# Second front of a two-layer transformer kernel: eight weight pieces preloaded, left-out half steps, three one-hot places, another order of the last chain

### Which function is being tuned?

```python
def _L1_moe(xf, gate_w, w1, w2, w3):            # 2048 tokens of 512
    top_w, top_i = top_k(softmax(xf @ gate_w.T), 6)
    # tokens sorted by expert, at most 512 per expert
    h = silu(einsum('ecd,edi->eci', xb, w1)) * einsum('ecd,edi->eci', xb, w3)
    ob = einsum('eci,eid->ecd', h, w2)           # inner width 352
    y = zeros((T, D)).at[t_s].add(ob[buf_idx] * w_s[:, None])
    return y
...
    shared = silu(xf @ sw1) * (xf @ sw3) @ sw2   # inner width 2 * 352
x = x + _L0_ffn_ref(_L0_cond_ref(x, fside, fside, ...), ...)
x = x + _L1_ffn_ref(_L1_cond_ref(x, fside, fside, ...), ...)
```

### What does the change do?

Eight weight pieces of layer 1 (27 to 34, the two shared experts) are on the chip before the front starts: six in `AHEAD`, two in `ST`. Their low halves are all made by VectorE, in one go ahead of the first sum; GpSimd makes those of pieces 35 to 50. The shared experts lie in places 4 and 5 of the weight buffers, where they lay in 0 and 1. The shared blocks begin a half step earlier (half step 3), with no block in half steps 14, 22, 30 and 32. The one-hots have three places, and their matmuls stand two half steps behind them, where it was one. At the end three blocks (29 to 31) stand between the last one-hots, where there were two, and `r_wts` comes later.

```diff
@@ -84,8 +84,8 @@
             out.append((0, e, c * 1024, 1024, e * 3072 + c * 1024, "pool" if 3 <= len(out) < 15 or len(out) % 2 else "dve"))
     for m, e in enumerate([32, 33] + list(range(32))):
         for c in range(4):
-            pool = c % 2 == 1 if m < 2 else m < SLOTS1
-            out.append((1, e, c * 1088, 1088, (m % SLOTS1) * 4352 + c * 1088, "pool" if pool else "dve"))
+            pool = 2 <= m < SLOTS1
+            out.append((1, e, c * 1088, 1088, (m + 4) % SLOTS1 * 4352 + c * 1088, "pool" if pool else "dve"))
     return out
 
 
@@ -94,12 +94,14 @@
 
 
 
-AHEAD = (17, 18, 19, 20, 29, 30)
+
+AHEAD = (17, 18, 19, 20, 27, 28, 29, 30, 33, 34)
+AHEAD_AT = (18432, 21504, 0, 24576, 3072)
 RING = [k for k in range(len(PIECES)) if k not in AHEAD]
 
 
 def place1(e):
-    return ((e + 2 if e < 32 else e - 32) % SLOTS1) * 4352
+    return (e % SLOTS1 if e < 32 else e - 32 + 4) * 4352
 
 
 def low_count(k):
@@ -419,23 +421,26 @@
             yield "h_low", n - 2
         if 1 <= j:
             yield "down", n - 3
-        if j == 20:
+        if j in (20, 22, 24, 26):
+            yield "w_load", 27 + (j - 20) // 2
+        if j == 28:
             yield from loads(2, 51)
-        if j in (22, 24):
-            yield "w_load", 29 + (j - 22) // 2
+        if j in (36, 38):
+            yield "w_load", 33 + (j - 36) // 2
     while half[0] < 64:
         yield from next_half()
         yield from after_half()
     yield from turn_made()
     for i in range(4):
         yield "y_load", i
-    yield from splits(2)
     for i in range(2):
         yield "pick", i
-    yield from loads(2, 51)
-    yield from splits(2)
+    yield from splits(8)
     yield "x_sum", 0
     yield "f_tanh", NT
+
+
+    BLOCK_AT = dict(zip([k for k in range(3, 36) if k not in (14, 22, 30, 32)], range(32)))
 
     def shared(b, what):
 
@@ -458,9 +463,10 @@
             yield "k_back", s + 8
         for h in (0, 1):
             slot = 2 * s + h
-            b = slot - 4 if slot < 32 else {33: 28, 35: 29}.get(slot, -9)
+            b = BLOCK_AT.get(slot, -9)
             yield from shared(b, "gu_pe")
-            yield from shared(b - 1, "h_turn")
+            if b >= 0:
+                yield from shared(b - 1, "h_turn")
             yield from shared(b, "gu")
             if h == 1 and s % 4 == 1 and s > 1:
                 yield "r_pos", 4 + s // 4 - 1
@@ -468,9 +474,10 @@
             elif h == 1 and 1 <= s <= NT:
                 yield "logit", f - 1
             for g in range(3):
-                if 0 <= slot - 1 - 2 * (4 * g + 6) < 6:
-                    yield "hot_pe", 6 * g + slot - 1 - 2 * (4 * g + 6)
-            yield from shared(b - 2, "down")
+                if 0 <= slot - 2 - 2 * (4 * g + 6) < 6:
+                    yield "hot_pe", 6 * g + slot - 2 - 2 * (4 * g + 6)
+            if b >= 0:
+                yield from shared(b - 2, "down")
             if h == 1 and s % 4 == 1 and 1 < s <= NT:
                 yield "logit", f - 1
             if h == 0 and 4 <= s + 2 < NT:
@@ -491,29 +498,39 @@
                     yield "r_place", g
                 if g < 3 and 0 <= slot - 2 * (4 * g + 6) < 6:
                     yield "hot", 6 * g + slot - 2 * (4 * g + 6)
-        yield from weights(2 if s < 4 else 1, 51)
-    yield "r_wts", 7
+        if 1 <= s < 15:
+            yield from splits(2 if s in (5, 9) else 1)
+        yield from loads(2, 51)
+
     yield "r_place", 3
-
-    for q in range(18, 21):
-        yield "hot", q
+    yield from shared(29, "gu_pe")
+    yield from shared(28, "h_turn")
+    yield from shared(29, "gu")
+    yield from shared(27, "down")
+    yield "hot", 18
+    yield "hot", 19
     yield from shared(30, "gu_pe")
     yield from shared(29, "h_turn")
+    yield "hot_pe", 18
+    yield "hot", 20
     yield from shared(30, "gu")
+    yield "hot_pe", 19
     yield from shared(28, "down")
-    for q in range(21, 24):
-        yield "hot", q
+    yield "hot", 21
+    yield "hot_pe", 20
+    yield "hot", 22
     yield from shared(31, "gu_pe")
-    for q in range(18, 21):
-        yield "hot_pe", q
     yield from shared(30, "h_turn")
-    yield from shared(29, "down")
-    for q in range(21, 24):
-        yield "hot_pe", q
+    yield "hot_pe", 21
+    yield "hot", 23
+    yield "hot_pe", 22
+    yield "hot_pe", 23
     yield "table1", 0
     for j in range(3):
         yield "gather", R1 + j
     yield from shared(31, "gu")
+    yield "r_wts", 7
+    yield from shared(29, "down")
     yield from shared(31, "h_turn")
     yield from shared(30, "down")
     yield from shared(31, "down")
@@ -663,13 +680,11 @@
         wk0 = sb("wk0", [P, NT, 2])
         sl0 = sb("sl0", [P, 2 * NT], U32)
 
-        def pair(ap):
-            return ap.rearrange("p (a r n) -> p a r n", a=2, r=4)
-
 
         A0 = RT[0][:, :, :].rearrange("p q c -> p (q c)").bitcast(F16).rearrange("p (n c) -> p n c", n=32)
         B0 = RT[1][:, 0:2, :].rearrange("p q c -> p (q c)").bitcast(F16)[:, 0:32 * NB0].rearrange("p (n j) -> p n j", n=32)
-        AB = [pair(W[:, 26112:27136]) for W in (Whi, Wlo)]
+        AB = [[W[:, at:at + 512].rearrange("p (r n) -> p r n", r=4) for W, at in pair]
+              for pair in (((Whi, 26112), (Whi, 26624)), ((Wlo, 26112), (Wlo, 26624)), ((Whi, 27136), (Wlo, 27136)))]
         idt = OT[:, 0:128]
         idx = [sb("idx0", [P, 39], U32), posb[:, :].bitcast(U32)]
 
@@ -681,7 +696,7 @@
         d_pick = [sem(f"d_pick{i}") for i in range(2)]
         d_first = sem("d_first")
         d_w = [sem(f"d_w{i}") for i in range(2)]
-        d_ahead = [sem(f"d_ahead{i}") for i in range(6)]
+        d_ahead = [sem(f"d_ahead{i}") for i in range(len(AHEAD))]
         d_g = [sem(f"d_g{i}") for i in range(3)]
         d_t = [sem(f"d_t{i}") for i in range(4)]
         d_row = [sem(f"d_row{i}") for i in range(6)]
@@ -745,7 +760,7 @@
             l, e, c0, cw, at, who = PIECES[k]
             if k in AHEAD:
                 m = AHEAD.index(k)
-                to = 18432 + 3072 * (m // 2)
+                to = AHEAD_AT[m // 2]
                 return (Whi, Wlo)[m % 2][:, to:to + 2 * cw].bitcast(F32), d_ahead[m], 16
             m = RING.index(k)
             return ST[m % 2][:, 0:cw], d_w[m % 2], 16 * (m // 2 + 1)
@@ -943,7 +958,8 @@
                     eng.wait_ge(*low(RING[RING.index(k) - 2]))
                 if k in AHEAD and l == 1:
 
-                    eng.wait_ge(b_down, R0)
+
+                    eng.wait_ge(b_down, R0 + {24576: 0, 0: NT, 3072: 2 * NT}[AHEAD_AT[AHEAD.index(k) // 2]])
                 at, there, count = staged(k)
                 S.dma_start(at, WD[l][e][:, c0:c0 + cw]).then_inc(there, 16)
 
@@ -1179,8 +1195,11 @@
 
                     for j in AHEAD[2:4]:
                         eng.wait_ge(*low(j))
-                if k == 27 + 4 * 5:
-                    for j in AHEAD[4:]:
+                if k == 33:
+                    for j in AHEAD[6:8]:
+                        eng.wait_ge(*low(j))
+                if k == 35:
+                    for j in AHEAD[4:6] + AHEAD[8:]:
                         eng.wait_ge(*low(j))
                 if spare(k) is not None:
                     eng.wait_ge(b_down, spare(k) + 1)
@@ -1507,13 +1526,13 @@
 
             def hots(h):
 
-                A16, B16 = AB[h % 2][:, 0], AB[h % 2][:, 1]
-                if h >= 2:
-                    eng.wait_ge(r_tab, 1 + h - 1)
+                A16, B16 = AB[h % 3]
+                if h >= 3:
+                    eng.wait_ge(r_tab, 1 + h - 2)
                 else:
                     eng.wait_ge(b_down, S1)
 
-                    for j in AHEAD[4:]:
+                    for j in AHEAD[6:8]:
                         eng.wait_ge(*low(j))
                 n0 = 4 * h % 24
                 V.tensor_tensor(A16, bc(iota16[:, :].unsqueeze(1), [P, 4, P]),
```

### What did one profiled run look like?

The page is one execution under the profiler, slowest core; times in us unless marked ns, Lnnn a source line. Parts: engine busy times, 40 slices in busy tenths (PEclk is TensorE's granted clock), DMA queues, the critical chain, the costliest instruction groups (busy, mean ns, idle before and its releaser), DMA issues.

```text
span 1595.7 us, 23690 instructions
## 1 busy us (share of the span) xinstructions
PE 1342.5 (84%) x8220; PEld 813.3 (51%) x8220; DVE 1002.2 (63%) x1748; ACT 740.9 (46%) x1262; POOL 604.9 (38%) x466
## 2 busy tenths in 40 slices
PE   0146574789897599898899999999999999999998
PEld 0023352344443356565465666666666666666664
DVE  8999988988887467877635444444444444444222
ACT  4466655455455443333145444444454445444332
POOL 2344433433442443231024444443444444444443
PEclk9987767899999699998899999999999999999999
DMA  3556654688985787872158889989998989898664
GB/s 101 174 174 188 158 118 114 139 187 185 242 194 147 197 185 149 160 146 71 37 142 223 203 196 210 203 199 210 199 209 197 208 195 207 197 210 183 110 114 74
DMA packets 225234, 269.38 MB, mean 169 GB/s; under 512 B 149664, under 2 KB 149792, under 8 KB 224992
## 3 DMA queue, kind: packets, MB, share of 16 engines
q1 hardware_dynamic: 188464, 175.84, 43.5%
q0 software_dynamic: 36656, 92.03, 29.9%
HBM read 167.87 MB, written 70.32 MB: 149 GB/s over the span
## 4 chain that ended last, share of the span: by engine, by line
PE 60%; DVE 24%; issue 7%; DMA 4%; ACT 3%; POOL 0%; SPq 0%; POOLq 0%; ACTq 0%; DVEq 0%
PE psG L1797 33%; PE psO L1846 19%; DVE wkFD L1342 5%; PE psH L1814 3%; DVE wkFD L1324 2%; DMA ST<-W 2%; DMA XSp<-XG 2%; PE psX L1758 2%; DVE wkFN L1317 2%; DVE wkFD L1313 1%; DVE wkFN L1349 1%; DVE wkFN L1327 1%; DVE XG L1386 1%; DVE H L1622 1%; DVE wkFD L1334 1%
## 5 line engine op out<-in xcount | busy, mean ns | idle before, releaser
L1797 PE MATMUL psG<-Whi,XSp 128*128 128x352 f16 (+2 forms) x3000 | 672.5, 330 | 15.5 <-issue 9.8
L1797 PEld LDWEIGHTS psG<-Whi,XSp 128*128 128x128 f16 x3000 | 296.4, 100 | 216.4 <-issue 38.9
L1846 PE MATMUL psO<-Whi,HS 128*128 128x512 f16 (+1 forms) x1180 | 394.3, 387 | 0.0
L1797 PE MATMUL psG<-Wlo,XSp 128*128 128x352 f16 (+2 forms) x1500 | 389.9, 330 | 0.0
L1046 POOL DMA_INDIRECT out<-OB,posb x128 | 202.8, 1585 | 415.6 <-ACT OB L1250 406.4
L1603 DVE SCALAR_TENSOR_TENSOR Wlo<-ST,Whi 128x1088 f16<-128x1088 f32 (+1 forms) x117 | 151.0, 1291 | 225.0 <-ACT Whi L1196 209.4
L1622 DVE SCALAR_TENSOR_TENSOR H<-H,psG 128x352 f32<-128x352 f32 (+1 forms) x215 | 105.4, 490 | 239.4 <-ACT H L1215 216.6
L1846 PE MATMUL psO<-Wlo,HS 128*128 128x512 f16 (+1 forms) x590 | 228.6, 387 | 0.0
L1215 ACT ACTIVATE H<-psG 128x352 f32<-128x352 f32 (+1 forms) x215 | 95.4, 444 | 227.8 <-PE psG L1797 226.3
L1797 PEld LDWEIGHTS psG<-Wlo,XSp 128*128 128x128 f16 x1500 | 149.5, 100 | 94.2 <-issue 6.6
L1846 PEld LDWEIGHTS psO<-Whi,HS 128*128 128x128 f16 x1180 | 117.7, 100 | 119.9 <-issue 9.0
(11 more groups left out here) (220 smaller groups left out, 1537.7 us busy)
## 6 DMA issues: line engine op xcount, KB each, us to landing
ST<-W SPq DMA_DIRECT2D x134, 544.0 KB
ST<-W SPq DMA_DIRECT2D x23, 512.0 KB
slots<-OB SPq DMA_DIRECT2D x39, 256.0 KB
wkK<-fT SPq DMA_DIRECT2D x32, 256.0 KB
xrows<-XG SPq DMA_DIRECT2D x20, 256.0 KB, 4.4
y0rows<-x SPq DMA_DIRECT2D x8, 512.0 KB, 5.3
y0rows<-OB POOLq DMA_DIRECT2D x16, 256.0 KB, 5.1
out<-OB SPq DMA_DIRECT2D x16, 256.0 KB
```

The lines of the kernel that those rows point to most:

```text
L1797: op = M.matmul(o, hx[:, x, q * P:q * P + P], w(half_, off + c, nn), start=first, stop=last)
L1846: op = M.matmul(psO[bank(o)][:, :], hs(n)[:, x, q * P:q * P + P], columns[n](half_, off0 + q * 512, 512), start=(q == 0 and x == 0 and hal ...
```

### What were the times without the change?

| what | before |
|---|---|
| median of 3 runs | 1594.59 us |
| the profiled execution, its own time | 1597.61 us |
| its span in the profile | 1595.7 us |
| TensorE (PE) busy | 1342.5 us, 84% |
| VectorE (DVE) busy | 1002.2 us, 63% |
| ScalarE (ACT) busy | 740.9 us, 46% |
| GpSimd (POOL) busy | 604.9 us, 38% |

### What was predicted before the run?

TensorE sets the end, so time can only come out of its idle time in the second front, 500 to about 800 us. Written sum: 1594.6 - 7 - 6 + 1 = 1588.6, clock 3 us: about 1586; predicted 1585 us, range 1574 to 1596.

### Did it help?

The edit saved 0.54% of the run time.

The kernel after takes 1586.41 us, the median of 7 runs (1580.77 to 1588.11), against 1594.59 us (1590.36 to 1602.32) before: ratio 0.9946, 95% interval 0.9927 to 0.9964. It is 8.2 us faster, where 9.6 were forecast. The profiled execution took 1586.95 us, its span is 1585.1 us.

What follows compares the result with a forecast made beforehand.

Steps and rivals of the forecast that it cites:

- the start: Start of the second front: picks and first sum about 3 us earlier, 4 us more idle time filled; together 7 us.
- the waits for one-hots: Middle and last chain: third place, later one-hot matmuls and blocks 29 to 31 save 6 of 13.9 us of waits.
- four more loads: Before 500 us: four more weight loads, 544 KB each, charged with 1 us.
- the clock: Start of the second front: a somewhat better granted clock, in the stretch at 0.50, gives back another 3 us.
- The left-out half steps: Second front: they let VectorE catch up but move block work later; counted as nothing.

### Why was the prediction right in its time, and wrong in one step and in its sum?

The forecast was 1585 us (1574 to 1596), from 1594.59; measured are 1586.41, and 8.2 us less than before where 9.6 were forecast.

**The sum was wrong, and the near hit is luck.** The forecast took 7 us off for the start, 6 us for the waits for one-hots, added 1 us for four more loads, and took off 3 us for the clock. From 1594.6 that gives 1582.6 and then 1579.6 us; it was written as 1588.6 and about 1586. The slip of 6 us is as large as the term for the one-hots, of which no gain can be measured. Its terms added up to 15 us, nearly twice the 8.2 us measured.

**The main cause.** The gain is made in the first steps of the second front, by the preload of eight weight pieces with their low halves on VectorE. With this part alone, and blocks, one-hots and last chain as before, the kernel took 1585.87 us against 1592.78, ratio 0.9958; the whole change has 0.9946, and the intervals overlap. TensorE is busy 36.45 us from 500 to 560 us with this part alone, where it was 29.44. That VectorE makes all the low halves is needed for it: with GpSimd making four of the eight again the ratio was 0.9992 (0.9974 to 1.0009), and the first row of summed tokens came 7.7 us later. About half of that delay is VectorE being slowed by GpSimd; the rest is ScalarE, and VectorE behind it, waiting for GpSimd's low halves, which start late (an estimate from the timeline).

Lengths of the front are counted below from the last eviction of layer 0 on ScalarE to TensorE's first transposes of routed rows of layer 1, in one profile each.

**The start, forecast at 7 us.** Right in size. The first row of summed tokens reaches TensorE 2.5 us earlier after the end of layer 0 (14.33 us against 16.86; 3 were forecast), and the first block of the shared experts 7.0 us earlier (20.40 against 27.39). The reason given, that the first sum waits for the picks and these for GpSimd's low half, was too simple. The picks did stand behind GpSimd's low half and come 2.8 us earlier. But after the change the sum doesn't wait for them: it waits for VectorE's eight low halves, and starts 1.0 us earlier after the end of layer 0 (11.36 us against 12.34). The other 1.5 us come from the sum itself, 0.74 us in place of 2.29, since GpSimd makes no low half beside it. The Trainium skill, "SBUF — State Buffer", section "Who interferes with whom", has it that a VectorE instruction with two SBUF inputs contends with a GpSimd instruction that reads SBUF, and that whichever comes second blocks. For the sums the trace agrees: 2.29 and 2.72 us when they began 0.5 and 1.0 us behind a GpSimd low half, 0.74 and 0.75 alone. One case doesn't fit: where GpSimd made four of the low halves, a low half on VectorE that began 0.25 us ahead of GpSimd's took 8.05 us in place of 1.29. There the one that came first was held up, so for this the measurement decides.

**The middle and the last chain, forecast at 6 us. This is the step that failed:** "The third place and placing the one-hot matmuls a half step later should remove those of the middle", with blocks between those of the last chain. The waits for one-hots went, 13.9 to 2.5 us, but 13.6 us appeared before the transposes of the token tiles, where there was 1.0. TensorE arrives earlier at a bank that VectorE's copy of the logits has not yet freed. All waits of TensorE that the profile lists from 560 us to the end of the front are 25.6 us before, 26.5 with the preload alone and 26.8 after. The last chain (from 740 us) did gain, 10.8 and 9.5 us of waits against 3.7 after; the middle lost it again, 14.8 and 17.0 against 23.1. VectorE limits these steps: with about 1 us more of its work at each of 18 one-hots the front grew by 10.0 us.

**The left-out half steps, counted as nothing.** No effect that is clear of the noise. Without them the kernel took 1587.69 us (0.9970, 0.9953 to 0.9987), not faster. The third place is not idle, though. With the left-out half steps, the earlier first block and the new last chain, but only two one-hot places and the matmuls one half step behind, the kernel took 1592.33 us (0.9998, 0.9987 to 1.0009). That is 6.5 us more than with the preload alone, and the third place with the later matmuls gives that back. So in the new layout the third place does save time, as much as the 6 us forecast or more, but the layout it came with costs about as much. How this cost divides between the left-out half steps, the earlier first block and the last chain was not tried, nor the third place in the old layout.

**The last chain.** Counted from the end of layer 0, the table's last operation starts at 270.1 us after, 271.4 with the preload alone and 280.4 before: most of what it gains is inherited from the start, 1.3 us are left for the new order of everything behind it. A new wait came with it: the last routing weights are stored late, and the first gather goes out 5.0 us behind the table. With that store early the kernel took 1583.10 us against 1592.02 (0.9943, 0.9926 to 0.9960), and the front 0.8 us less: blocks cover most of it.

**The four more loads, charged with 1 us.** They cost nothing that shows: layer 0's last eviction starts at 509.69 us, against 510.01.

**The clock, forecast at 3 us.** Its direction is right: granted 0.65 and 1.00 in the stretches from 520 and from 540 us, where it was 0.50 and 0.80. It isn't a separate gain that could be measured here, as it came with TensorE being busier; the first stretch, from 500 us, fell from 0.85 to 0.76.

It isn't settled how the preload's gain divides between less weight work in the first steps and the earlier first sum, as the low halves ahead of the picks weren't tried with the preload. Both have a part: with GpSimd making four of the low halves the first row came 5.2 us later than before the change, and the kernel was still no slower than before. Nor is it settled whether the rest of the change is worth 1 or 2 us or costs them.

### What carries over to other kernels?

Ask of each wait whether its releaser was late by a missing buffer or by its own queue. If the releaser is the busiest engine of that stretch (17.6 us of 20 here), a third buffer can turn much of the wait into one for that engine's next result: here, in the new layout, 19.0 us of waits for one-hots became 2.5, and 1.0 us of waits for the logits' copy became 13.6. What is left needs that engine's work to shrink or move out of the stretch. Test each part of a change alone: here the third place paid about 8 us in its layout, and the layout cost nearly as much. Add up the terms of a forecast twice. Doubling one piece of an engine's work is a cheap test of whether it sets the pace. Before moving a small operation to the end of a chain, look at who waits for the store behind it.

### What did the runs show of the hardware?

A VectorE sum of two SBUF tensors (128x512 float32) took 0.74 us alone and 2.29 to 2.72 us beside a GpSimd subtraction that reads SBUF. A low half on VectorE (128x1088) spanned 8.05 us in place of 1.29 while GpSimd made three low halves in a row, though it had begun 0.25 us ahead of the first of them; GpSimd's own spans stayed near 2.2 us each. A fourth one, which began 0.2 us behind a low half on VectorE, took 3.18 us. The program of the kernel after, the same up to there in all variants, came to the last eviction of its first layer anywhere from 506.5 to 510.3 us in seven profiles, which is nearly half of the effect that was looked for; a front is therefore better measured from its own start.
